# One transformer block on one core: clears move to ScalarE, the q and k projections become three float32r passes, and the timetable is rewritten

## The chip, the cores and the metric

The kernel runs on one core of a Trainium2 chip. The core has five engines that run their own instruction lists in order and meet at semaphores: TensorE (PE in the profile; its weight loads are listed apart as PEld), VectorE (DVE), ScalarE (ACT), GpSimd (POOL) and SyncE (SP, which here only issues DMAs). The metric is the device time of one execution in microseconds (us).

## What is computed

The reference, cut to what matters (16 sequences of 256 tokens, width 128, 16 heads of 8):

```python
mod = (_silu(L0_c) @ L0_wmod).reshape(16, 6, 1, -1)       # shift, scale, gate: one row per sequence
h = _layernorm(x) * (1 + ca) + sa
Q, K, V = h @ Wq, h @ Wk, h @ Wv                          # split into 16 heads of 8
Q, K = _rope(Q), _rope(K)
attn = softmax(causal(Q K^T / sqrt(8)))
x = x + ga * ((attn V) @ Wo)
h = _layernorm(x) * (1 + cb) + sb
# feed-forward in 4 x 1024 tokens... top 2 of 8 experts with a capacity, and 2 shared experts
y  = sum over kept experts of  comb * (silu(h Wg) * (h Wu)) Wd
sh = silu(h ws_gate) * (h ws_up) ws_down
x = x + gb * (y + sh)
```

All inputs and outputs are float32. float32r is float32 with fewer bits that TensorE multiplies in one pass; a product is kept accurate by splitting both factors into a float32r part ("hi") and the rest ("lo"), and adding hi*hi, hi*lo and lo*hi.

## The kernel before

**Tiling.** Attention runs over 16 batches b (one sequence of 256 tokens each), the feed-forward part over 8 groups i of 512 tokens (two batches). For a batch: two layer-norm tiles are turned by TensorE (`x_turn`), ScalarE applies scale and shift (`h1`, line 581), TensorE makes q, k and their pair-swapped copies in plain float32 with 256 columns per product (`qk.0`, `qk.1`, lines 985 and 986) and v (line 992). VectorE multiplies by the rope table (`rope.0`, `rope.1`, line 790), POOL adds the halves (`add`, 513), ScalarE and POOL split q and k into hi and lo (`hi` 608, `lo` 517).

**Through DRAM.** SP writes hi and lo to a scratch tensor (`put`, 348) and reads them back in the layout that the scores want: three loads of q (`get_q`, 359), twelve of k (`get_k`, 371), three more of k (`get_late`, 389). k goes block-diagonally by head into one of three buffers `k_apart[b % 3]`, whose other places must be zero. So each of these buffers is cleared once before its first load (POOL memsets, lines 442 and 451), and so are the four v buffers `v_ones` (line 483), which also hold columns of ones.

**Two rounds of scores.** For each batch TensorE computes the scores twice in 12 rounds: `max.0` to `max.11` (1008 adds the causal mask, 1010 the scores) for VectorE's row maxima (`dmax`, 798), then, after the negated maxima have been turned (`neg` 805, `m_turn` 1021, `m_copy` 614) and stored by four small DMAs into rows of q (`m_put`, 379), `exp.0` to `exp.11` (1040; the last four, 1044, use `q_late`, made by POOL, 479, and ScalarE, 634). ScalarE takes the exponential (624), POOL masks the triangles (`mask`, 524), TensorE multiplies by v (`values`, 1060), and the result goes through two turns and the output projection to `x1` (531). Two banks of PSUM (accumulators) serve the max rounds and two the exp rounds, so round r waits until round r-2 has been read.

**Feed-forward.** Router logits (1102), top 2, counts and weights come from VectorE and POOL (`rexp`, a power on POOL at line 547; `cum`, 556). Ten experts follow (`gu`: six products of 512 columns each, in float32r, 1123 to 1125; `down`, 1154, in plain float32). Gate and up weights are split into hi and lo in five parts while batches 5 to 9 run: a part is loaded by ScalarE's queue behind `on_copy` (line 660), copied to hi by ScalarE (651), and POOL subtracts behind `x1` (535). With the first part, after batch 4, goes the load of all down weights (654).

**Order.** No engine looks for work: each runs its stages in the order of a timetable, `ATTENTION` and `FEED` (a due time per stage, plus a period per batch or group) and `ONCE` (stages that run once). `stages_of` sorts the due times; only their order matters, and every stage waits on semaphores for its inputs. A stage that waits holds up all later stages of its engine.

Of the kernel before, what the change touches and what calls it, by code (L numbers as in the profile page):

```python
# [7 lines left out]
F32 = mybir.dt.float32  # L8
# [6 lines left out]
P = 128  # L15
# [30 lines left out]
ONCE = {  # L46
    "dve": """
        gate_sizes 33.03""",
    "pool": """
        clear_v.3 -16.68, clear_k.2 8.38, clear_v.0 21.22, ones_rows 25.85, clear_late 35.64,  # L50
        mask_rows 38.65, clear_k.1 40.42, feed_constants 42.60, clear_v.1 43.13, own_rows 48.53,
        clear_v.2 57.61""",
    "sp": """
        put_gates 24.08, load_gates 32.13""",
# [4 lines left out]
        x_turn 0.00, qk.0 3.34, qk.1 3.98, v 13.28, max.0 22.11, max.1 22.50, max.2 24.07, max.3 24.49,  # L59
        max.4 25.39, max.5 27.65, max.6 28.22, max.7 29.77, max.8 30.57, max.9 31.33, max.10 32.20,  # L60
        max.11 33.99, m_turn 36.76, exp.0 40.94, exp.1 41.97, exp.2 43.43, exp.3 43.79, exp.4 45.09,
        exp.5 46.41, exp.6 46.78, exp.7 48.07, exp.8 50.64, exp.9 51.40, exp.10 52.92, values.0 53.15,
        exp.11 53.85, values.1 54.11, values.2 54.30, values.3 55.27, values.4 56.24, o_turn 59.06,
        on_turn 62.03, wo 64.60""",
    "act": """
        h1 0.00, hi 6.58, v_copy 17.60, m_copy 36.03, late_act.1 38.60, aexp.0 40.15, aexp.1 41.32,
        aexp.2 41.70, aexp.3 42.70, aexp.4 42.82, late_act.0 43.03, aexp.5 44.41, aexp.6 47.88,
        aexp.7 49.73, aexp.8 50.40, aexp.9 51.23, aexp.10 52.14, aexp.11 52.42, o_copy 55.72,
        on_copy 61.35""",
    "dve": """  # L70
# [61 lines left out]
def block_kernel(nc, x, wqkv, wo, gate_w, wgu, wd, c, wmod, rope, out):  # L132
# [3 lines left out]
    with ExitStack() as ctx:  # L136
# [6 lines left out]
        def sem(name):  # L143
# [8 lines left out]
        wturn_sb = sb("wturn_sb", [P, 2 * D])  # L152
        wo_sb = sb("wo_sb", [P, D])
# [31 lines left out]
        h1T = sb("h1T", [P, S])  # L185
        turned = sb("turned", [P, 2, 2, S])
# [24 lines left out]
        h2_hi0 = sb("h2_hi0", [P, N], F32R)  # L211
        h2_lo0 = sb("h2_lo0", [P, N], F32R)
# [36 lines left out]
        max_ones = probs[NU - 1][0:2 * NG, :]  # L249
# [3 lines left out]
        c_loaded, wmod_loaded, weights_loaded, ffn_loaded, gates_loaded = (  # L253
            sem("c_loaded"), sem("wmod_loaded"), sem("weights_loaded"), sem("ffn_loaded"), sem("gates_loaded"))
# [950 lines left out]
```

## Time and profile before

| | us |
|---|---|
| three timed runs | 499.69, 501.04 (median), 501.99 |
| the profiled execution, its own time | 502.77 |
| its span from first to last instruction | 501.0 |
| TensorE busy in the span | 462.8 (92%) |
| GpSimd, VectorE, ScalarE busy | 366.5, 347.0, 242.7 |
| granted TensorE clock, mean | 0.955 |

A clock of 1.0 is 2.4 GHz and 0.5 is 1.2 GHz. TensorE's busy time counts a matmul's modelled length, and the matmuls overlap, so the distance between the starts of neighbouring matmuls is what one costs in a full stream. The profiled execution lies 1.73 us above the median of the timed runs.

### The profile page before, as it was taken

Reading aid. Unit: us, or ns where it says so; the run is one execution under the profiler, and the core shown is the slowest. Engines: PE = TensorE matmul, PEld = TensorE weight load, DVE = VectorE, ACT = ScalarE, POOL = GpSimd, SP = SyncE. Lnnn points to the kernel's source line nnn. Section 1 sums busy time; section 2 is a strip of 40 time slices with the busy share of each in tenths; the row PEclk is TensorE's granted clock in tenths of the full one; section 3 lists DMA queues with packets and bytes.
Section 4 is the critical chain, followed back from the end, with each engine's and each line's share of the span. In section 5 each row is a group of like instructions: output and inputs, shape, how many; then the busy total and the mean of one; then the engine's idle time right before and its main releaser. Section 6 shows DMA issues by size and latency. Waiting matters only on the chain.

```text
span 501.0 us, 8898 instructions
## 1 busy us (share of the span) xinstructions
PE 462.8 (92%) x2923; PEld 319.2 (64%) x2953; DVE 347.0 (69%) x786; ACT 242.7 (48%) x464; POOL 366.5 (73%) x400
## 2 busy tenths in 40 slices
PE   3547989999979999999999789999999999999996
PEld 2424756777747777667766547676767676666663
DVE  6768668888858888888778725857576666655431
ACT  1101646787738777668776725242333333333221
POOL 8585767777885889889686885977768686849453
PEclk9857789999989999999999959999999999999999
DMA  7153833243343443333430030131222323141430
GB/s 217 46 132 92 184 82 121 82 123 119 105 147 100 145 119 111 106 96 110 124 104 25 5 154 16 43 127 65 105 82 88 101 92 133 58 148 43 154 98 22
DMA packets 34806, 50.44 MB, mean 101 GB/s; under 512 B 4936, under 2 KB 29544, under 8 KB 33736
## 3 DMA queue, kind: packets, MB, share of 16 engines
q1 hardware_dynamic: 33896, 47.90, 30.2%
q10 hardware_dynamic: 864, 1.97, 1.4%
q8 instruction: 24, 0.39, 0.3%
q14 instruction: 22, 0.18, 0.1%
HBM read 38.30 MB, written 10.63 MB: 98 GB/s over the span
## 4 chain that ended last, share of the span: by engine, by line
PE 81%; DVE 3%; issue 2%; POOL 2%; ACT 1%; ACTq 0%; DVEq 0%; POOLq 0%
PE ps_b L1154 14%; PE ps_o L1060 10%; PE ps_s L1010 10%; PE ps_s L1123 7%; PE ps_s L1125 7%; PE ps_s L1124 7%; PE ps_s L1040 6%; PE ps_s L1008 5%; PE ps_s L1044 4%; PE ps_b L992 1%; PE ps_t L1073 1%; DVE mx L798 1%; PE ps_b L985 1%; PE ps_a L985 1%; PE ps_b L986 1%
## 5 line engine op out<-in xcount | busy, mean ns | idle before, releaser
L798 DVE TENSOR_REDUCE mx<-ps_s 128x2 f32<-128x512 f32 (+1 forms) x192 | 127.0, 686 | 41.3 <-PE ps_s L1010 38.3
L624 ACT ACTIVATE probs<-ps_s 128x512 f32<-128x512 f32 x192 | 112.9, 598 | 30.2 <-PE ps_s L1044 18.6
L934 DVE TENSOR_TENSOR v_ones<-turned,ps_s 128x512 f32<-128x512 f32 x80 | 54.6, 684 | 78.6 <-ACT turned L687 28.5
L524 POOL TENSOR_SCALAR_AFFINE_SELECT probs<-probs 128x512 f32<-128x512 f32 (+1 forms) x96 | 75.3, 796 | 44.9 <-ACT probs L624 44.8
L566 POOL TENSOR_TENSOR v_ones<-v_ones,k_apart 128x512 f32<-128x512 f32 x64 | 84.0, 1324 | 30.3 <-DVE v_ones L934 22.7
L1010 PE MATMUL ps_s<-k_apart,q_all 96*128 96x512 f32 x192 | 104.1, 546 | 0.0
L687 ACT ACTIVATE turned<-ps_s 128x512 f32<-128x512 f32 x80 | 47.8, 599 | 88.5 <-PE ps_s L1125 88.1
L1154 PE MATMUL ps_b<-v_ones,wd_sb 128*128 128x512 f32 x160 | 80.4, 596 | 0.2 <-POOL v_ones L566 0.2
L1008 PE MATMUL ps_s<-mask_q,ident_b 128*128 128x256 bf16 (+1 forms) x162 | 51.7, 319 | 14.3 <-POOL mask_q L447 6.2
L547 POOL TENSOR_TENSOR ex<-euler,ldif 128x32 f32<-128x32 f32 x8 | 43.4, 5431 | 24.7 <-DVE ldif L862 24.7
L1060 PE MATMUL ps_o<-probs,v_ones 128*32 128x128 f32 (+1 forms) x1024 | 57.8, 345 | 0.4 <-POOL probs L524 0.4
L1040 PE MATMUL ps_s<-q_all,k_apart 104*128 104x256 f32 x256 | 56.0, 303 | 0.3 <-ACT probs L624 0.2
L479 POOL TENSOR_SCALAR q_late<-q_all,own 104x512 fp32r<-104x512 f32 x32 | 50.0, 1574 | 6.9 <-DMA q_all<-mT 6.2
L1040 PEld LDWEIGHTS ps_s<-q_all,k_apart 104*128 104x128 f32 x256 | 45.7, 196 | 5.5 <-ACT probs L624 0.6
L1008 PEld LDWEIGHTS ps_s<-mask_q,ident_b 128*128 128x128 bf16 x192 | 19.2, 100 | 42.9 <-issue 19.4
L1123 PE MATMUL ps_s<-gates_mid,wgu_hi 128*128 128x512 f32 x80 | 44.6, 558 | 0.0
L1123 PE MATMUL ps_s<-h_hi,wgu_hi 128*128 128x512 f32 x80 | 44.1, 551 | 0.0
L1010 PEld LDWEIGHTS ps_s<-k_apart,q_all 96*128 96x128 f32 x192 | 40.7, 212 | 0.4
L1060 PEld LDWEIGHTS ps_o<-probs,v_ones 128*32 128x32 f32 x1024 | 25.4, 111 | 22.0 <-issue 16.8
L634 ACT ACTIVATE q_late<-q_all,own 104x512 fp32r<-104x512 f32 x32 | 23.0, 718 | 30.5 <-DMA q_all<-mT 30.5
L1154 PEld LDWEIGHTS ps_b<-v_ones,wd_sb 128*128 128x128 f32 x160 | 27.8, 189 | 10.6 <-issue 5.3
L1044 PE MATMUL ps_s<-q_late,k_late 104*128 104x512 f32 x64 | 31.5, 500 | 1.7 <-POOL q_late L479 1.7
(159 smaller groups left out, 809.3 us busy)
## 6 DMA issues: line engine op xcount, KB each, us to landing
k_apart<-comb_rows SPq DMA_DIRECT2D x8, 2048.0 KB, 7.0
qk_rows<-hilo SPq DMA_DIRECT2D x16, 512.0 KB, 2.8
q_all<-qk_rows SPq DMA_DIRECT2D x48, 128.0 KB, 2.9
k_apart<-qk_rows SPq DMA_DIRECT2D x192, 32.0 KB
k_late<-qk_rows SPq DMA_DIRECT2D x48, 64.0 KB, 2.2
out<-x_all SPq DMA_DIRECT2D x8, 256.0 KB, 2.4
q_all<-mT SPq DMA_DIRECT2D x64, 8.0 KB
gates_ends<-in_wgu ACTq DMA_DIRECT2D x3, 256.0 KB, 3.9
```

The lines of the kernel that those rows point to most:

```text
L524: g.affine_select(out=v, in_=v, compare_op=ALU.is_ge, fill=0.0, base=0, pattern=[[0, NA if u < NG else 2 * NA], [1, P]], channel_multiplie ...
L566: g.tensor_tensor(h, h, w.rearrange("i (t e p) -> i e t p", t=T, e=E)[:, k - NSH], ALU.mult).then_inc(hid_weighed, 1)
L624: s.activation(probs[u][:, 512 * half:512 * half + 512], ps_s[2 + r % 2][:, :], ACT.Exp, scale=SCALE).then_inc(exp_done, 1)
L798: v.reduce_max(mx[:, 1 if heads == 2 else 0, NG * a + head:NG * a + head + heads], ps_s[r % 2][:, :].rearrange("p (g q) -> p g q", g=heads ...
L934: v.tensor_tensor(hid[(NX * i + k) % NH], silu[k % 2], ps_s[2 * (k % 2) + 1][:, :], ALU.mult).then_inc(hid_ready, 1)
L1008: mm(view[:, :, keys - P:keys], ident_b[:, :], mask_q[:, 0:heads, :], start=True, stop=False, skip_group_check=True)
L1010: mm(view[:, :, :], q_all[b % NQ][0:KS, a, P * t:P * t + P], k_apart[b % NQ][0:KS, a, head:head + heads, 0:keys], start=False, stop=True, ...
L1040: ins = mm(bank[:, S * m:S * m + S], k_apart[b % NQ][0:KM, a, g, 0:P], q_all[b % NQ][0:KM, a, :], start=m == 0, stop=m == 1, skip_group_ch ...
L1044: ins = mm(bank[:, :], k_late[b % NQ][0:KM, a, :], q_late[b % NL][0:KM, a, :, :].rearrange("k g q -> k (g q)"), start=True, stop=True)
L1060: ins = mm(ps_o[W * a:W * a + W, row:row + w], v_ones[b % NV][:, t, NG * a + g, :], probs[NG + a // 2 if t else u][:, at:at + w], start=u ...
L1123: mm(bank, w_hi, h2_hi[i % 2][:, :], start=True, stop=False)
L1154: mm(ps_b[:, :], wd_sb[:, k * D:k * D + D], hid[(NX * i + k) % NH], start=k == 0, stop=k == NX - 1, skip_group_check=True).then_inc(down_d ...
```

## The change

1. **Clears.** The zeros come no longer from POOL memsets but from ScalarE, which copies a small zeroed tile over each buffer (`clear_k`, `clear_v`); POOL only writes the ones (`ones_v`). The first one stands in front of everything but the first activation, the others are in the timetable.
2. **q and k projections.** Each plain float32 product becomes three float32r products of the same 256 columns (`split_product`). This needs the weights split once (two copies on ScalarE, two subtractions on VectorE) and, for each batch, `h1_high` (ScalarE, 128x256) and `h1_low` (VectorE, 128x256) between `h1` and `qk.0`.
3. **Loads.** For batch 0 the q loads and four k loads are issued by ScalarE (`get_first`), the other eight by SP. The ones rows of `k_apart` are put at times of their own (`put_ones`), no longer behind `get_k`. The wait for all small weights is split in two.
4. **Weight splitting.** The five parts have stages of their own (`w_load`, `w_high`, `w_low`), spread over batches 0 to 9, with one buffer in place of two. The load of the down weights (`load_down`) moves to the start.
5. **Memory.** Some tiles share space with others (`on`, `onT`, `gated`, `h2_hi`, `h2_lo`).
6. **Timetable.** All due times are new.

```diff
+    "act": """
+        clear_v.0 -30.31, load_down 4.61, clear_k.2 10.83, clear_v.3 23.55, clear_v.2 25.89,
+        get_first 26.03, clear_v.1 28.87, clear_k.1 29.00, w_load.0 45.73, w_high.0 73.90, w_load.1 112.27,
...
-            g.memset(k_apart[0][:, :, :, :].bitcast(F32), 0.0).then_inc(k_clear[0], 1)
             rstd_of(0)
...
-            def clear_k(_, n):
-                g.memset(k_apart[n][:, :, :, :].bitcast(F32), 0.0).then_inc(k_clear[n], 1)
...
+            def clear_k(_, n):
+                s.activation(k_apart[n][:, :, :, :].rearrange("p a g q -> p (a g) q"),
+                             zeros.unsqueeze(1).to_broadcast([P, NA * NG, S]), ACT.Copy).then_inc(k_clear[n], 1)
...
+            clear_k(0, 0)
+            act.wait_ge(qkv_loaded, 16 * 2)
+            s.activation(wqk_hi[:, 0, :], wqkv_sb[:, 0:2 * D], ACT.Copy).then_inc(wqk_hi_done, 1)
+            act.wait_ge(wturn_ready, 2)
+            s.activation(wqk_hi[:, 1, :], wturn_sb[:, :], ACT.Copy).then_inc(wqk_hi_done, 1)
...
+            def h1_high(b):
+                act.wait_ge(h1_copied, b + 1)
+                if b > 0:
+                    act.wait_ge(qk_ready, 2 * b)
+                s.activation(h1_hi[:, :], h1T[:, :], ACT.Copy).then_inc(h1_hi_done, 1)
...
+            def h1_low(b):
+                dve.wait_ge(h1_hi_done, b + 1)
+                if b > 0:
+                    dve.wait_ge(qk_ready, 2 * b)
+                v.tensor_tensor(h1_lo[:, :], h1T[:, :], h1_hi[:, :].bitcast(F32), ALU.subtract).then_inc(h1_lo_done, 1)
...
+            def split_product(dst, w_hi, w_lo, x_hi, x_lo):
...
+                mm(dst, w_hi, x_hi, start=True, stop=False)
+                mm(dst, w_hi, x_lo, start=False, stop=False)
+                return mm(dst, w_lo, x_hi, start=False, stop=True)
...
             def qk_project(b, j):
                 bank = (ps_b, ps_a)[j]
-                pe.wait_ge(h1_copied, b + 1)
+                pe.wait_ge(h1_lo_done, b + 1)
...
-                mm(bank[:, 0:S], wqkv_sb[:, D * j:D * j + D], h1T[:, :], start=True, stop=True)
-                mm(bank[:, S:2 * S], wturn_sb[:, D * j:D * j + D], h1T[:, :], start=True, stop=True
-                   ).then_inc(qk_ready, 1)
+                for o in range(2):
+                    w_hi, w_lo = wqk_hi[:, o, D * j:D * j + D], wqk_lo[:, o, D * j:D * j + D]
+                    ins = split_product(bank[:, S * o:S * o + S], w_hi, w_lo, h1_hi[:, :], h1_lo[:, :])
+                ins.then_inc(qk_ready, 1)
...
+            def w_load(_, part):
+                if part:
+                    act.wait_ge(w_lo_done, part)
+                else:
+                    act.wait_ge(mod_ready, 1)
+                s.dma_start(h2T, wgu[:, columns(part)]).then_inc(w_loaded, 16)
```

Three places show what the new timetable makes of it. First ScalarE at the start. Before, it did this between the first `h1` (L581) and the second `v_copy` (L601):

```order
L581 ACTIVATE h1T<-ps_a,mod 128x256
L608 ACTIVATE hilo<-qk 128x512
L581 ACTIVATE h1T<-ps_a,mod 128x256
L601 ACTIVATE v_ones<-ps_b 128x16x8 x2
L608 ACTIVATE hilo<-qk 128x512
L581 ACTIVATE h1T<-ps_a,mod 128x256
```

Now, from the `h1` of batch 1 (L604) on, with clears (L594 of v, L590 of k), DMA issues and `h1_high` (L620):

```order
L604 ACTIVATE h1T<-ps_a,mod 128x256
L620 ACTIVATE h_hi<-h1T 128x256
L594 ACTIVATE v_ones<-probs 128x1024 x2
L644 DMA q_all<-qk_rows 32x4x256 x3
L648 DMA k_apart<-qk_rows 8x4x256 x4
L637 ACTIVATE hilo<-qk 128x512
L594 ACTIVATE v_ones<-probs 128x1024
L630 ACTIVATE v_ones<-ps_b 128x16x8 x2
L590 ACTIVATE k_apart<-probs 128x4096
L604 ACTIVATE h1T<-ps_a,mod 128x256
L620 ACTIVATE h_hi<-h1T 128x256
```

Behind the second `h1` now stand two clears, the seven loads of batch 0, a third clear of v, the copy of v, and the clear of batch 1's k buffer, all ahead of batch 2's `h1`.

Second TensorE where the maxima of batch 0 are turned (`m_turn`). Before, it did this from `max.11` of batch 0 on:

```order
L1008 MATMUL ps_s<-mask_q,ident_b 128x512
L1010 MATMUL ps_s<-k_apart,q_all 128x512
L985 MATMUL ps_b<-h1T,wqkv_sb 128x256
L986 MATMUL ps_b<-h1T,wturn_sb 128x256
L985 MATMUL ps_a<-h1T,wqkv_sb 128x256
L986 MATMUL ps_a<-h1T,wturn_sb 128x256
L1021 MATMUL ps_t<-ident,neg_mx 32x128 x2
L1008 MATMUL ps_s<-mask_q,ident_b 128x2x128
```

Now, from the same `max.11` of batch 0 (L1073 and L1075 are the rounds, L1057 is v, L1086 is `m_turn`):

```order
L1073 MATMUL ps_s<-mask_q,ident_b 128x512
L1075 MATMUL ps_s<-k_apart,q_all 128x512
L1057 MATMUL ps_b<-wqkv_sb,h1T 128x128 x2
L1073 MATMUL ps_s<-mask_q,ident_b 128x2x128
L1075 MATMUL ps_s<-k_apart,q_all 128x512
L1086 MATMUL ps_t<-ident,neg_mx 32x128 x2
```

The projections of batch 2 have gone up among the max rounds, and v of batch 2 and the first max round of batch 1 now stand ahead of the turn.

Third POOL where attention ends. Before, from the first four masks of batch 14 (L524) to `q_late` of batch 15 (L479):

```order
L524 AFFINE_SELECT probs<-probs 128x4x128 x4
L428 TENSOR_SCALAR ve<-mv 128x4
L430 TENSOR_TENSOR rstd<-ve,minus_half 128x4
L524 AFFINE_SELECT probs<-probs 128x1024 x2
L547 TENSOR_TENSOR ex<-euler,ldif 128x32
L556 TENSOR_TENSOR past<-past,sel_b 128x8 x4
L479 TENSOR_SCALAR q_late<-q_all,own 104x4x128 x2
```

Now the same stretch (L531 are the masks, L554 is the power, L486 is `q_late`):

```order
L531 AFFINE_SELECT probs<-probs 128x4x128 x3
L554 TENSOR_TENSOR ex<-euler,ldif 128x32
L531 AFFINE_SELECT probs<-probs 128x4x128
L531 AFFINE_SELECT probs<-probs 128x1024 x2
L563 TENSOR_TENSOR past<-past,sel_b 128x8 x4
L439 TENSOR_SCALAR ve<-mv 128x4
L441 TENSOR_TENSOR rstd<-ve,minus_half 128x4
L486 TENSOR_SCALAR q_late<-q_all,own 104x4x128 x2
```

The power of the first router now stands between the third and the fourth mask of batch 14.

## Rows read from the trace of the kernel before

**Rows 1.** Windows: start:end, length, busy us (instructions) per engine, PEclk, DMA share, GB/s.

```profile
0.00:34.00 34.00, 13.71 (x41) 9.89 (x42) 24.17 (x52) 4.43 (x8) 24.61 (x39) 0.83 0.46 125
141.70:161.70 20.00, 17.48 (x143) 11.65 (x145) 13.84 (x27) 11.73 (x24) 12.79 (x14) 0.91 0.38 104
161.70:251.50 89.80, 89.80 (x796) 64.72 (x807) 75.80 (x153) 66.24 (x131) 76.04 (x82) 1.00 0.39 113
278.00:300.00 22.00, 17.64 (x141) 9.83 (x141) 9.90 (x39) 10.38 (x20) 19.61 (x20) 0.77 0.20 78
300.00:491.00 191.00, 190.78 (x805) 130.57 (x798) 114.72 (x307) 64.58 (x117) 133.02 (x115) 1.00 0.24 90
```

**Rows 2.** Timeline, first 13 us: start us, length, engine, line, output<-inputs, count.

```profile
1.98 3.51 POOL L442 MEMSET k_apart<- 128x4096 f32 x1
2.69 2.88 DVE L750 TENSOR_SCALAR gates_ends<-gates_ends 16x128 f32<-16x128 f32 x1 [2.69 <-ACT gates_ends L578]
8.96 3.97 DVE L763 COPY turned<-rope_sb 128x128 f32<-128x128 f32 x4
```

**Rows 3.** Timeline, 22 to 35 us: batch 0 from `put` to the first max round.

```profile
22.10 0.34 SPq L348 DMA_DIRECT2D qk_rows<-hilo  x1
...
25.54 1.08 POOL L495 TENSOR_SCALAR_AFFINE_SELECT probs<-probs 8x1024 f32<-8x1024 f32 x1
...
26.11 4.07 SPq L371 DMA_DIRECT2D k_apart<-qk_rows  x12
...
33.22 0.65 POOL L447 TENSOR_SCALAR_AFFINE_SELECT mask_q<-mask_q 128x512 bf16<-128x512 bf16 x1
...
34.01 0.37 PE L1008 MATMUL ps_s<-mask_q,ident_b 128*128 128x256 bf16 x1 [6.21 <-POOL mask_q L447]
```

**Rows 4.** Timeline of TensorE, 45 to 52 us: `m_turn` and `exp.0` of batch 0.

```profile
46.22 0.38 PE L1021 MATMUL ps_t<-ident,neg_mx 128*32 128x128 f32 x2
...
51.55 0.63 PE L1040 MATMUL ps_s<-q_all,k_apart 104*128 104x256 f32 x2
```

**Rows 5.** Timeline of TensorE in a full stream: float32 products, then float32r ones.

```profile
203.72 0.60 PE L985 MATMUL ps_a<-h1T,wqkv_sb 128*128 128x256 f32 x2
...
204.58 0.38 PE L1021 MATMUL ps_t<-ident,neg_mx 128*32 128x128 f32 x2
...
210.41 0.40 PE L1040 MATMUL ps_s<-q_all,k_apart 104*128 104x256 f32 x2
210.66 0.28 PE L1008 MATMUL ps_s<-mask_q,ident_b 128*128 128x256 bf16 x1
```

**Rows 6.** Groups by line and shape: count, busy us, mean ns.

```profile
L1040 PEld LDWEIGHTS ps_s<-q_all,k_apart 104*128 104x128 f32 x256 | 45.7, 196 | 5.5 <-ACT probs L624 0.6 <-DMA q_all<-mT 0.4
L647 ACT ACTIVATE onT<-ps_t 128x256 f32<-128x256 f32 x16 | 6.1, 379 | 1.7 <-PE ps_t L1079 1.7
L924 DVE TENSOR_TENSOR h_lo<-wmod_sb,h_hi 128x512 fp32r<-128x512 f32 x4 | 2.9, 733 | 0.0
L479 POOL TENSOR_SCALAR q_late<-q_all,own 104x512 fp32r<-104x512 f32 x32 | 50.0, 1574 | 6.9 <-DMA q_all<-mT 6.2
```

**Rows 7.** Timeline of SP's queue; last the page's DMA issues (us to landing).

```profile
205.40 2.98 SPq L379 DMA_DIRECT2D q_all<-mT  x4
209.30 0.35 SPq L348 DMA_DIRECT2D qk_rows<-hilo  x1
...
213.29 4.07 SPq L371 DMA_DIRECT2D k_apart<-qk_rows  x12
...
k_late<-qk_rows SPq DMA_DIRECT2D x48, 64.0 KB, 2.2
```

**Rows 8.** Timeline around the stall behind the load of the down weights.

```profile
135.84 0.38 ACTq L654 DMA_DIRECT2D wd_sb<-in_wd  x1
...
144.69 0.27 PE L1008 MATMUL ps_s<-mask_q,ident_b 128*128 128x256 bf16 x1 [2.52 <-issue]
```

**Rows 9.** Timeline of POOL at the end of attention.

```profile
281.71 5.43 POOL L547 TENSOR_TENSOR ex<-euler,ldif 128x32 f32<-128x32 f32 x1
```

More of the change, by code:

```diff
@@ L58 @@
     "pe": """
[L59 to L63, printed above, removed]
@@ L64 @@
-        on_turn 62.03, wo 64.60""",
+        x_turn 0.00, qk.0 3.36, qk.1 6.24, v 10.03, max.0 28.13, max.1 28.38, max.2 29.00, max.3 30.13,
+        max.4 31.21, max.5 32.49, max.6 32.90, max.7 35.12, max.8 35.95, max.9 36.82, max.10 40.52,
+        max.11 40.75, m_turn 44.18, exp.0 49.21, exp.1 49.85, exp.2 51.71, exp.3 52.61, exp.4 53.60,
+        exp.5 55.34, exp.6 57.25, exp.7 58.03, values.0 58.17, exp.8 59.69, exp.9 59.79, values.1 60.45,
+        exp.10 61.11, values.2 62.38, exp.11 63.13, values.3 64.72, values.4 66.30, o_turn 70.12,
@@ L65 @@
+        on_turn 73.04, wo 74.13""",
     "act": """
[L66 to L69, printed above, removed]
+        h1 0.00, h1_high 0.95, hi 11.15, v_copy 12.93, m_copy 44.19, late_act.1 49.01, aexp.0 50.95,
+        aexp.1 51.10, aexp.2 51.66, aexp.3 52.04, aexp.4 54.74, aexp.5 55.61, late_act.0 56.04,
@@ L77 @@
+        mask.2 70.64, mask.3 72.62, mask.4 74.75, mask.5 75.20, x1 95.74""",
     "sp": """
-        put 0.00, get_q 0.30, get_k 11.43, get_late 13.80, m_put 30.50""",
+        put 0.00, get_q 0.74, get_k 3.23, get_late 8.93, m_put 25.10""",
 }
@@ L486, in clear_v @@
                     for t in range(NT):
-                        g.memset(pair[:, t, :, o, 16 * o + DK:16 * o + 2 * DK], 1.0).then_inc(v_clear[n], 1)
+                        g.memset(pair[:, t, :, o, 16 * o + DK:16 * o + 2 * DK], 1.0).then_inc(v_ready_ones[n], 1)
             def ones_rows(_):
@@ L608, in hi, with get_first @@
                 s.activation(hilo[:, 0, :, :], qk[:, :, :], ACT.Copy).then_inc(hi_done, 1)
+            def get_first(_):
+                act.wait_ge(qk_stored, 16)
+                rows = qk_rows[0].rearrange("(a r) (s j) q -> r a s j q", a=NA, s=2)
+                for slot, lo in enumerate((0, 0, 1)):
+                    s.dma_start(q_all[0][W * slot:W * slot + W, :, :].bitcast(F32), rows[:, :, lo, 0, :]
+                                ).then_inc(q_loaded[0], 16)
+                for g in range(NG):
+                    at = 2 * W + DK * g
+                    s.dma_start(k_apart[0][at:at + DK, :, g, :].bitcast(F32), rows[DK * g:DK * g + DK, :, 0, 1, :]
+                                ).then_inc(k_loaded[0], 16)
             def m_copy(b):
@@ L755, in _ @@
             norm(0)
[L756 removed]
+            dve.wait_ge(qkv_loaded, 16 * 2)
             pairs = wqkv_sb[:, 0:2 * D].rearrange("p (n o) -> p n o", o=2)
@@ L941, in final @@
                                 ).then_inc(out_ready, 1)
-            run("dve", {"gate_sizes": gate_sizes, "stats": stats, "norm": norm, "rope": rope_turn, "dmax": row_max, "neg": neg,
+            run("dve", {"gate_sizes": gate_sizes, "h1_low": h1_low, "stats": stats, "norm": norm, "rope": rope_turn, "dmax": row_max, "neg": neg,
                         "onorm": onorm, "gated": gated_of, "stats2": stats2, "norm2": norm2, "route": route,
```

167 lines of the change are left out of this document (88 added, 79 removed).

## Prediction

> **What bounds the kernel now.** I read the table of windows first, because the mean (TensorE 92% busy) hides stages with different limits. From 161.7 to 251.5 us and in the feed-forward part from 300 to 491, TensorE is busy all the time (89.80 of 89.80 and 190.78 of 191.00), at full clock [rows 1]. What lies between the starts of its matmuls there is what the kernel pays. The first window holds six batches, 14.98 us each. The losses are elsewhere: the start, where TensorE works 13.71 us of 34; the stretch from 141.7 to 161.7, busy 17.48 of 20.00 at a clock of 0.91; and the passage from attention to feed-forward, 278 to 300, busy 17.64 of 22.00 at 0.77 [rows 1]. I then read the timeline of each.
>
> At the start two VectorE operations look absurdly long: a 16x128 operation takes 2.88 us, a group of four small copies 3.97. A GpSimd memset of 128x4096 runs beside the first, begins 0.71 us ahead of it and ends 0.08 before it (1.98 + 3.51 = 5.49 against 2.69 + 2.88 = 5.57) [rows 2]. VectorE was held. Batch 0 then goes through DRAM: `put` at 22.10, twelve k loads from 26.11 to 30.18, and its first max round at 34.01, which had waited 6.21 us, in the end for `mask_q`, written by GpSimd until 33.87; the ones rows that GpSimd writes end at 26.62 [rows 3]. `m_turn` of batch 0 follows at 46.22 and `exp.0` at 51.55 [rows 4]. From there on the exp rounds run too and TensorE fills up.
>
> **Start-up: -4.5 us, bounds -7 and +0.5.** *The chain to `put`.* The memsets held VectorE for 2.88 and 3.97, for work that would need a few tenths; the second hold, some 3.5 too long, stands in front of the rope products. Added on the chain: `h1_high` at 0.38 (a 256-column ScalarE operation), `h1_low` at 0.37 (half of 733 ns for 512 columns) and two subtractions that split the weights, 0.7 [rows 6]; that leaves -2.0. GpSimd's three writes of ones (1.08 each) [rows 3] now stand ahead of batch 0's `add`, in time that its memsets used to fill; I let 0.4 of them reach it. The ScalarE clear ahead of the first `h1` has 4096 columns, and no row has such an operation: the nearest is 0.379 us for 256 [rows 6]. If all of that went by the column it would take 6.1, if half were fixed 3.4. I take 4 to 5, and as it needs no input I let it run while the first loads and layer norms do, at nothing; uncovered it costs up to 5, and +0.5 remains. So `put` of batch 0 falls 1.6 earlier, at 20.5.
>
> *From `put` to `max.0`.* SP's loads began 4.0 after `put` [rows 3]; it now issues eight of them at 0.34 each while ScalarE's queue takes the seven others, so the last issue is at 20.5 + 4.0 + 2.7 = 27.2 or sooner. The mask on GpSimd no longer waits behind a memset. I put `max.0` at 28.7, 1.5 behind the last issue and 5.3 earlier than before.
>
> *What is given back.* ScalarE clears batch 1's k buffer last, behind the seven issues, two more clears of v (about 1 us each by the column) and `v_copy`: 27.2 + 3 or so + 4 to 5 for the clear, about 35. Batch 1's twelve k loads wait for it, and so does `h1` of batch 2, queued behind it on ScalarE. On TensorE v of batch 2 and `max.0` of batch 1 now stand ahead of `m_turn` of batch 0; those k rows are there 7 us after the clear (4 for twelve issues, 2 to 3 to land), about 42.3. So `m_turn` falls at 42.5 to 44.5, 1.7 to 3.7 before 46.22, and `exp.0` 5.3 later (46.22 to 51.55 [rows 4]). TensorE has by then done some 1.8 us of work (v, a turn, max rounds) that came later before, which counts as gained. Together 3.5 to 5.5; I take 4.5. The bounds: 5.3 and the 1.8 both kept, 7; or an uncovered clear, +0.5.
>
> **Projections: -2.6 us, bounds +7.5 and -5.** In a full stream one projection (q or k) and its pair-swapped copy, two float32 products each as the trace records them, take 0.86 from start to start (203.72 to 204.58), and a batch has two: 1.72. Two float32r products of 256 columns start 0.25 apart (210.41 to 210.66) [rows 5], so twelve passes cost 1.50. That is 0.22 a batch, and 12 of 16 batches run where TensorE is the bound: 2.6. For the better end I let all twelve start 0.11 apart, 0.4 a batch saved, about 5. If each pass paid its weight load in full, 196 ns [rows 6], twelve would cost 2.35, 0.63 more per batch, +7.5 for twelve.
>
> A page speaks for that price: the Trainium skill, "TensorE: Matmul & The Clock Gate", section "LDWEIGHTS (loading the stationary operand)", gives columns divided by 1.2 in ns, 107 for 128 columns, and the section "Back-to-back issue gap" 256 columns at about 109 ns; not overlapped, twelve passes would be an estimate of 2.6 us, and the projections would lose 0.9 a batch. The trace disagrees: with 196 ns for a load the starts still lie 0.125 apart [rows 5, 6], so loads are covered.
>
> **Stall behind the down weights: -4.2 us, bounds 0 and -4.2.** At 135.84 ScalarE issues 640 KB of down weights; at 144.69 a max round starts after 2.52 us in which nothing on the engines is named as the releaser ("issue"): it waited for its k rows, which the same transfers delayed [rows 8]. Besides the idle time, the clock of 0.91 over 17.48 busy us costs 1.6. Together about 4.1 to 4.2. The load now goes at the start, where no k row is under way; the 256 KB parts go singly, and such lone parts lie in the window from 161.7 on, which has no gap at all [rows 1].
>
> **Passage to feed-forward: 0, bounds -3 and +3.** Its loss is 4.36 idle and 17.64 x 0.23 = 4.1 of clock, 8.4 in all [rows 1]. The power on GpSimd (5.43 us) [rows 9] now stands between masks 3 and 4 of batch 14, which makes `values` wait 1 to 1.5 us there; but it frees the router sooner, and `q_late` of batch 15 stands where it did. I find no net sign.
>
> **What costs nothing, and its cover.** Per batch ScalarE gets 0.38 more (66.24 of 89.80 busy) and VectorE 0.37 more (75.80 of 89.80) [rows 1]; both have 2.3 us or more a batch free ((89.80 - 75.80) / 6). The weight splitting on ScalarE, VectorE and GpSimd lies in the same idle time. Tiles that share space add waits, whose other side is long over.
>
> **Sum.** -4.5 - 2.6 - 4.2 + 0 = -11.3. Against the profiled execution's 502.77 that is 491.5; its 1.73 above the median leaves **490**.
>
> **The rivals.**
> *VectorE takes TensorE's place.* A cycle then has 12.6 us of VectorE work (75.80 / 6), 13.0 with `h1_low`. If `h1_low`, which reads two tiles in SBUF, is held by GpSimd as the first operations of [rows 2] were, by up to the 1.57 us of a `q_late` [rows 6], VectorE needs 14.6, as much as TensorE's new 14.76, and with its small waits the cycle stays at 14.98 or near. Then the 2.6 goes, and part of the start, whose layer norms go through VectorE: 493 to 498. For it speaks that VectorE was held in [rows 2]; against, that those were not such operations, and that one hit per batch fits into 2 us. The Trainium skill, "SBUF — State Buffer", section "SBUF: two separate sides", says that VectorE and GpSimd share a port pair as an exclusive lock for a whole instruction, and that an operation with two SBUF inputs is blocked by a GpSimd operation that reads SBUF; the trace agrees for the memsets (2.88 us), and by that rule `h1_low` would wait.
>
> *The passes are not cheaper.* The 7.5 us worse and the 2.6 not gained undo most: about 500, no change. The rows on covered loads speak against it.
>
> *The start gives everything back and the cycle too:* only the stall's 4.2 stays, 496 to 500.
>
> *Slower: SP's loop becomes the bound.* In the new steady order `max.0` of a batch stands ahead of the previous `m_turn`. So a ring closes: `max.0`, turn (0.35 later), `m_put` 0.82 after that, 2.98 long, `put`, k loads 3.99 later whose last is issued 3.73 after the first, and landing, for which 2.2 is the nearest row [rows 5, 7]: 14.1 us. That is under 14.76, by 0.7. If loads land later, as in [rows 8], it sets the cycle; above 15.9 us for all twelve batches the 11.3 is gone, and at 16.5 the kernel ends near 511. For it speaks the small slack; against, that the stall of [rows 8] had 640 KB beside it.
>
> **How the numbers follow.** The forecast case, three gains within 485 to 495: 0.55. VectorE, 493 to 498: 0.16. Better, under 485 (the passage gains 3, the start 7): 0.08. Passes not cheaper: 0.04; start and cycle given back: 0.07. SP's loop: 0.10, nearly all above 503.5. A measurement of this kernel tells about 0.5% (2.5 us) from no change, so "same" is 498.5 to 503.5: the passes (0.04), half of the start (0.03) and 0.03 of the other cases' upper ends. Faster 0.80, same 0.10, slower 0.10. The range reaches from 481 (start 7, projections 5 and a passage gain near 2 taken together are rarer still) to 500, which leaves SP's loop out (0.10) and a few hundredths at either end.
>
> **What would show it.** Right: VectorE's first operations at a few tenths; `put` near 20.5, `max.0` near 29, `m_turn` at 42.5 to 44.5, `exp.0` at 48 to 50; the six products of a half 0.12 to 0.13 apart; a cycle of 14.7 to 14.8; no idle near 142; the passage's loss at 8. Wrong: a first clear that ends behind the layer norms, `m_turn` at 46 again, a cycle of 15 or more, with VectorE filled (then `h1_low` longer than 0.4) or TensorE idle ahead of `max.0` (then SP's loop).

## The result, and the profile after

The changed kernel takes 497.23 us (median of 6 runs, 496.57 to 497.68), the kernel before in the same comparison 501.51 (6 runs, 499.69 to 502.57). The ratio is 0.9933, 95% interval 0.9905 to 0.9961: faster, by 0.7%, where 490 (2.2%) was forecast. The profiled execution has a span of 495.6 us, 5.4 below that of before; but the trace of before is of an execution (502.77) slower than all six of these, so 1 to 2 us of a difference between two traces can be scatter. One execution below, of run 8 (502.3 us), fell into a slower state of the chip and is left out of its ratio, though not of its median.

The same windows as in [rows 1], of the kernel after (the third still holds about six batches; the last is cut at 486, since feed-forward now ends sooner):

```profile
0.00:34.00 34.00, 16.41 (x62) 12.71 (x64) 18.75 (x57) 20.08 (x21) 18.76 (x63) 1.00 0.57 162
141.70:161.70 20.00, 18.43 (x163) 12.01 (x165) 18.31 (x34) 13.64 (x30) 16.01 (x18) 1.00 0.26 80
161.70:251.50 89.80, 88.91 (x812) 62.34 (x820) 77.48 (x150) 65.33 (x132) 70.95 (x77) 1.00 0.36 107
278.00:300.00 22.00, 18.23 (x185) 11.81 (x185) 12.21 (x44) 15.72 (x29) 19.53 (x20) 1.00 0.26 99
300.00:486.00 186.00, 186.00 (x746) 127.36 (x745) 107.61 (x303) 60.06 (x112) 131.59 (x119) 1.00 0.24 90
```

The stage that was full before has gaps now (88.91 of 89.80). The passage at 278 to 300 idles nearly as long (3.77 us) but keeps the clock at 1.00 (0.77 before). To place the gain, follow the start of the output projection (`wo`) of a batch on TensorE:

| start of `wo`, us | before | after | difference |
|---|---|---|---|
| batch 3 | 122.47 | 124.09 | +1.62 |
| batch 5 (behind the stall at 142) | 156.52 | 155.99 | -0.53 |
| batch 13 | 275.90 | 275.92 | +0.02 |
| end of the span | 501.0 | 495.6 | -5.4 |

By these two traces the three gains forecast (start, projections, stall) add up to nothing by batch 13, and the whole gain lies behind it, where none was forecast.

The timeline of the start, of after:

```profile
2.71 3.60 ACT L590 ACTIVATE k_apart<-probs 128x4096 fp32r<-128x4096 f32 x1
2.83 0.21 DVE L795 TENSOR_SCALAR gates_ends<-gates_ends 16x128 f32<-16x128 f32 x1 [1.65 <-ACT gates_ends L585]
...
19.58 0.34 SPq L359 DMA_DIRECT2D qk_rows<-hilo  x1
...
30.14 0.37 PE L1073 MATMUL ps_s<-mask_q,ident_b 128*128 128x256 bf16 x1 [4.16 <-DMA k_apart<-qk_rows]
30.43 1.46 POOL L462 MEMSET k_late<- 128x512 f32 x3
30.91 3.62 ACT L590 ACTIVATE k_apart<-probs 128x4096 fp32r<-128x4096 f32 x1
31.02 1.26 SPq L400 DMA_DIRECT2D k_late<-qk_rows  x3
32.38 0.38 SPq L359 DMA_DIRECT2D qk_rows<-hilo  x1
35.13 1.25 SPq L372 DMA_DIRECT2D q_all<-qk_rows  x3
...
44.83 0.37 PE L1073 MATMUL ps_s<-mask_q,ident_b 128*128 128x256 bf16 x1 [3.45 <-DMA k_apart<-qk_rows]
45.43 0.63 PE L1086 MATMUL ps_t<-ident,neg_mx 128*32 128x128 f32 x2
...
49.31 0.39 SPq L359 DMA_DIRECT2D qk_rows<-hilo  x1
50.22 0.78 SPq L353 DMA_DIRECT2D gates_mid<-gate_rows  x1
...
63.52 0.37 PE L1073 MATMUL ps_s<-mask_q,ident_b 128*128 128x256 bf16 x1 [5.58 <-issue]
```

What was to be gained at first is gained: VectorE's first operation takes 0.21 us (2.88), `put` of batch 0 comes at 19.58 (22.10), its first max round at 30.14 (34.01). Then each step waits for a DMA: batch 1's `put` (32.38) stands on SP behind loads that wait for GpSimd's clearing of `k_late` (30.43 to 31.89); batch 1's first max round waits 3.45 us and holds up `m_turn` of batch 0 (45.43); batch 2's rows are loaded while 1 MB of gate rows is under way, and its first max round waits 5.58 us. Neither of these two chains is new: in the kernel before, `put` of batch 1 (34.26) stood behind the same loads of `k_late`, and the gate rows (issued from 50.94) ahead of batch 2's loads. The change moved neither.

The timelines of VectorE, GpSimd and TensorE in two cycles of after:

```profile
157.75 1.61 DVE L768 TENSOR_SCALAR xn<-x_all,mv,rstd 128x128 f32<-128x128 f32 x2
158.00 1.27 POOL L524 TENSOR_TENSOR hilo<-qk,hilo 128x512 fp32r<-128x512 f32 x1
159.28 2.69 DVE L853 TENSOR_REDUCE mx<-ps_s 128x2 f32<-128x512 f32 x4
160.06 0.58 PE L1075 MATMUL ps_s<-k_apart,q_all 96*128 96x512 f32 x1 [0.73 <-DVE mx L853]
...
187.75 0.66 DVE L768 TENSOR_SCALAR xn<-x_all,mv,rstd 128x128 f32<-128x128 f32 x2
```

The pair `xn` takes 0.66 us where only the end of a mask runs beside it on GpSimd, and 1.61 beside GpSimd's `lo`. It stands ahead of the maxima, and the max round at 160.06 waits 0.73 us for VectorE; four cycles have such a wait (0.84, 0.84, 0.73 and 0.73 us). In the kernel before, the pair was as long (beside GpSimd's `add`) and stood ahead of the maxima too:

```profile
175.45 1.62 DVE L724 TENSOR_SCALAR xn<-x_all,mv,rstd 128x128 f32<-128x128 f32 x2
...
177.85 2.07 DVE L798 TENSOR_REDUCE mx<-ps_s 128x2 f32<-128x512 f32 x3
```

There no max round between 161.7 and 251.5 us waited for it: TensorE had more of `values` to do between the first max rounds (the third started 2.52 us behind the first, at 178.61 and 176.09; in the cycle above 2.39 with the wait, 1.66 without).

### The profile page after: what moved, and what is told of

It is laid out like the page before. It is cut to its first block, busy times and chain, and to the rows that moved or that the text cites. A ratio compares the mean times of both kernels' runs of the same rounds, so it can differ in the third digit from the quotient of the medians.

```text
span 495.6 us, 9098 instructions
## 1 busy us (share of the span) xinstructions
PE 456.0 (92%) x2987; PEld 311.4 (63%) x3017; DVE 344.6 (70%) x805; ACT 259.3 (52%) x489; POOL 352.3 (71%) x393
## 4 chain that ended last, share of the span: by engine, by line
PE 80%; DVE 6%; DMA 4%; POOL 4%; SPq 2%; issue 2%; ACT 1%; ACTq 0%; DVEq 0%; POOLq 0%
PE ps_b L1214 14%; PE ps_o L1125 9%; PE ps_s L1075 9%; PE ps_s L1034 8%; PE ps_s L1036 8%; PE ps_s L1035 8%; PE ps_s L1105 5%; PE ps_s L1073 4%; PE ps_s L1109 3%; DMA q_all<-qk_rows 2%; DVE xn L768 2%; DVE mx L853 1%; PE ps_t L1138 1%; DMA qk_rows<-hilo 1%; PE ps_a L1169 1%
## 5 line engine op out<-in xcount | busy, mean ns | idle before, releaser
L665 ACT ACTIVATE probs<-ps_s 128x512 f32<-128x512 f32 x192 | 108.6, 593 | 41.4 <-PE ps_s L1105 19.4
L531 POOL TENSOR_SCALAR_AFFINE_SELECT probs<-probs 128x512 f32<-128x512 f32 (+1 forms) x96 | 75.1, 794 | 42.3 <-ACT probs L665 41.6
L1075 PE MATMUL ps_s<-k_apart,q_all 96*128 96x512 f32 x192 | 101.3, 541 | 3.5 <-DVE mx L853 3.3
L1214 PE MATMUL ps_b<-v_ones,wd_sb 128*128 128x512 f32 x160 | 76.5, 592 | 0.0
L1073 PE MATMUL ps_s<-mask_q,ident_b 128*128 128x256 bf16 (+1 forms) x162 | 51.2, 316 | 14.6 <-DMA k_apart<-qk_rows 7.6
L486 POOL TENSOR_SCALAR q_late<-q_all,own 104x512 fp32r<-104x512 f32 x32 | 50.5, 1588 | 6.3 <-DMA q_all<-mT 6.3
L1073 PEld LDWEIGHTS ps_s<-mask_q,ident_b 128*128 128x128 bf16 x192 | 19.1, 99 | 54.4 <-issue 26.7
L1105 PE MATMUL ps_s<-q_all,k_apart 104*128 104x256 f32 x256 | 47.6, 289 | 1.4 <-DMA q_all<-mT 0.9
L554 POOL TENSOR_TENSOR ex<-euler,ldif 128x32 f32<-128x32 f32 x8 | 43.5, 5438 | 7.2 <-DVE ldif L917 7.2
L1105 PEld LDWEIGHTS ps_s<-q_all,k_apart 104*128 104x128 f32 x256 | 40.3, 190 | 4.8 <-DMA q_all<-mT 1.7
L1075 PEld LDWEIGHTS ps_s<-k_apart,q_all 96*128 96x128 f32 x192 | 40.3, 210 | 0.5
L1034 PE MATMUL ps_s<-gates_mid,wgu_hi 128*128 128x512 f32 x80 | 39.5, 494 | 0.0
L1034 PE MATMUL ps_s<-hilo,wgu_hi 128*128 128x512 f32 x80 | 38.4, 480 | 0.0
L1125 PEld LDWEIGHTS ps_o<-probs,v_ones 128*32 128x32 f32 x1024 | 23.3, 109 | 19.6 <-issue 12.5
L1036 PE MATMUL ps_s<-gates_mid,wgu_lo 128*128 128x512 f32 x80 | 31.6, 395 | 0.0
L1036 PE MATMUL ps_s<-hilo,wgu_lo 128*128 128x512 f32 x80 | 31.6, 395 | 0.0
```

Of the source, the lines that this page charges most:

```text
L531: g.affine_select(out=v, in_=v, compare_op=ALU.is_ge, fill=0.0, base=0, pattern=[[0, NA if u < NG else 2 * NA], [1, P]], channel_multiplie ...
L665: s.activation(probs[u][:, 512 * half:512 * half + 512], ps_s[2 + r % 2][:, :], ACT.Exp, scale=SCALE).then_inc(exp_done, 1)
L1034: mm(dst, w_hi, x_hi, start=True, stop=False)
L1036: return mm(dst, w_lo, x_hi, start=False, stop=True)
L1073: mm(view[:, :, keys - P:keys], ident_b[:, :], mask_q[:, 0:heads, :], start=True, stop=False, skip_group_check=True)
L1075: mm(view[:, :, :], q_all[b % NQ][0:KS, a, P * t:P * t + P], k_apart[b % NQ][0:KS, a, head:head + heads, 0:keys], start=False, stop=True, ...
```

## The experiments

Each kernel was timed beside the kernel before on one chip, and the chips differ between groups of runs, so the ratios to before are compared first; "after" below is the changed kernel's 0.9933 and its 497.23.

**1. Plain float32 products in the changed kernel** (`on` and `onT` move to other space, since the unsplit weights are needed now).

```diff
-                for o in range(2):
-                    w_hi, w_lo = wqk_hi[:, o, D * j:D * j + D], wqk_lo[:, o, D * j:D * j + D]
-                    ins = split_product(bank[:, S * o:S * o + S], w_hi, w_lo, h1_hi[:, :], h1_lo[:, :])
+                for o, weights in enumerate((wqkv_sb, wturn_sb)):
+                    ins = mm(bank[:, S * o:S * o + S], weights[:, D * j:D * j + D], h1T[:, :], start=True, stop=True)
```

> The changed kernel with its q and k products put back to plain float32 (h1 times the unsplit weights); the splitting of h1 and of the weights still runs, so only TensorE's price changes. If twelve float32r passes save 0.22 us a batch, as predicted, this loses it: +2.6, about 499.8. If the float32 products cost 1.54 a batch in a full stream, as the distances from start to start in the trace of before add up to, and the twelve passes 1.50, as those of after do, it is 0.04 x 12 = +0.5, about 497.7, and the cycle from one turn of the maxima to the next stays at 14.9.

Measured 503.7 (0.48% above before, interval 0.19 to 0.76%), so 6 us more than after. The second theory falls: its 1.54 us left out that a float32 product also pushes back the matmul behind it. The size was above both theories, in a stream full of other waits; run 12 prices it in a stream with fewer.

**2. The load of the down weights early, alone in the kernel before** (the line moved from the first weight part to behind the first `h1`).

> The kernel before with one edit: the 640 KB load of the down weights is issued behind the first h1 on ScalarE and no longer with the first weight part. If that load alone made the stall at 142 us, the cycle that took 19.14 us falls to about 15 and the time by 4, to 497.5 (501.5 for before). If the 256 KB part that is issued in the same place is enough to delay the k rows, the cycle keeps 2 us or more of it and the gain is 2 or less.

498.35 (501.13 for before in this group), ratio 0.992 (0.989 to 0.995): 4.0 us less by the ratio, 2.5 to 5.5 by its interval (the medians differ by 2.8). The window of the stall, of this kernel:

```profile
141.70:161.70 20.00, 20.00 (x195) 14.23 (x195) 16.74 (x36) 14.15 (x28) 16.79 (x18) 1.00 0.39 119
```

No idle time is left, at full clock; before, 17.48 of 20.00 at 0.91 [rows 1]. The distance from the turn of batch 6 to that of batch 7 falls from 19.14 to 14.95, though the 256 KB part is still issued there (at 134.20). The 640 KB load was the cause, and 4.2 the right price.

**3. The first router's power back behind the masks of batch 14** (one due time on GpSimd).

> The changed kernel with one stage moved back: GpSimd's power of the first router stands again behind the last mask of batch 14, as before. If the early power is what shortened the passage to feed-forward (8.4 us lost before, 4.4 or so now), this gives it back: the granted clock falls there again and the time rises by 3.5 to 4.5, to about 501. If the passage gains from the other moves, nothing changes: 497.

502.98, ratio 1.0022 (0.9997 to 1.0047): 0.9% above after's ratio, 4.5 us, and 5.2 in the spans (500.8 against 495.6). GpSimd's rows of after, then of this kernel:

```profile
274.93 5.46 POOL L554 TENSOR_TENSOR ex<-euler,ldif 128x32 f32<-128x32 f32 x1
...
285.52 3.13 POOL L486 TENSOR_SCALAR q_late<-q_all,own 104x512 fp32r<-104x512 f32 x2
```

```profile
281.54 5.46 POOL L557 TENSOR_TENSOR ex<-euler,ldif 128x32 f32<-128x32 f32 x1
...
289.44 3.11 POOL L489 TENSOR_SCALAR q_late<-q_all,own 104x512 fp32r<-104x512 f32 x2
```

This kernel's window, its longest wait on TensorE there (the first product of the router's counts), and the two waits of the kernel before behind its power (the counts, and the late exp rounds of batch 15):

```profile
278.00:300.00 22.00, 16.01 (x117) 10.57 (x118) 8.49 (x29) 12.56 (x24) 17.31 (x18) 0.69 0.17 63
```

```profile
288.06 0.21 PE L1181 MATMUL ps_a<-sel_b,before_b 128*128 128x32 bf16 x1 [3.91 <-POOL past L566]
```

```profile
288.19 0.19 PE L1111 MATMUL ps_a<-sel_b,before_b 128*128 128x32 bf16 x1 [1.33 <-POOL past L556]
...
291.61 1.19 PE L1044 MATMUL ps_s<-q_late,k_late 104*128 104x512 f32 x2 [1.69 <-POOL q_late L479]
```

In after the power runs 6.6 us earlier, in time that GpSimd spent waiting. With it, the router's counts come earlier, and `q_late` of batch 15 is ready 3.9 us earlier. TensorE then waits for neither: its idle time there comes in pieces of at most 1.11 us, and the granted clock stays at 1.00. With the power late, TensorE waits 3.91 us for the counts (not for `q_late`), and the clock over the window is 0.69. By the spans this one place is nearly the whole gain of the change, 5.2 of 5.4 us; counted from `wo` of batch 13 to the end it is all of it (225.1 us before, 219.7 after, 225.6 here).

**4. The normalisation behind the first two maxima** (`norm` of batches 3 to 15, due 13.84 to 14.44).

> The changed kernel with VectorE's normalisation of batches 3 to 15 moved behind the first two maxima of the batch that is running. If four cycles of 15.7 to 15.9 us are long because the normalisation, held up 1.0 us by a GpSimd operation beside it, stands ahead of those maxima, and TensorE's third max round waits for them, the cycles fall to 14.9 to 15.0 and the time by 3 to 3.5, to about 494. If something else makes them long, or the x_turn that follows comes too late, no change or a loss: 497 to 499.

495.62, ratio 0.9873 (0.9844 to 0.9903): 0.6% below after, 3.0 us, as much as the four waits add up to (3.14). The same place as above, in this kernel:

```profile
157.63 1.29 DVE L856 TENSOR_REDUCE mx<-ps_s 128x2 f32<-128x512 f32 x2 [0.41 <-PE ps_s L1078]
158.83 0.59 DVE L771 TENSOR_SCALAR xn<-x_all,mv,rstd 128x128 f32<-128x128 f32 x2
...
158.70 0.58 PE L1078 MATMUL ps_s<-k_apart,q_all 96*128 96x512 f32 x1
```

The max round no longer waits, and the distances from turn to turn, 15.94, 15.79, 15.68 and 15.84 in four cycles of after, are 15.09, 14.92, 14.91 and 14.93.

**5 to 8. The start, one move at a time,** in the changed kernel (a pair of lines for each of 5, 6, 7 and 8):

```diff
-clear_late 47.26
+clear_late 14.80
-put_gates 20.44, load_gates 32.51
+put_gates 0.50, load_gates 4.00
-clear_k.1 29.00
+clear_k.1 10.90
-m_turn 44.18
+m_turn 44.12
```

> The changed kernel with GpSimd's clearing of the three k_late buffers moved from behind batch 1's lo to the idle time near 10 us. In the changed kernel SP's loads into the first of these buffers wait for that clearing until 31.0, and batch 1's put stands behind them (32.4). If that wait holds up the start, put of batch 1 falls to about 30, the first max round of batch 1 from 44.8 to about 42.5, and the time by 2, to 495. If the later loads wait for something else anyway, no change: 497.

> The changed kernel with the writing and the 1 MB of reloading of the gate rows moved ahead, to behind batch 0's put and behind the second ones rows (near 26 us), away from batch 2's q and k loads. If these transfers are what makes batch 2's first max round wait 5.6 us at 63.5, the wait falls to 2 or 2.5 and the time by 3, to 494. If the k rows are late for their late put (49.3) alone, the wait stays at 5 and the time at 497.

> The changed kernel with ScalarE's clear of batch 1's k buffer moved from 30.9 us, behind the loads of batch 0, into the idle time at 13.6. The prediction named this late clear as what gives the start back. If so, the first max round of batch 1 (44.8) comes 1 to 2 us sooner and the time falls by 1 to 2, to 495 or 496. If the k loads of batch 1 wait for its put (32.4, in DRAM at 35.1) and not for the clear (over at 34.5), it changes nothing: 497.

> The changed kernel with m_turn of every batch moved one place up on TensorE, ahead of the next batch's first max round. If that order is what delays the start, as the prediction had it, batch 0's turn comes at about 42.6 in place of 45.4, batch 2's put 2 us sooner, and the time falls by 2, to 495. If the stall at batch 2 stays as long because the gate rows are under way, less than 1; and if in the full stream the turn then waits for VectorE, the cycles grow by the 0.2 to 0.5 that it waits and nothing is gained: 497 to 500.

`max.0` in the table is the start of its product of scores, 0.02 us behind that of the mask:

| run | us | ratio to before | `max.0` of batch 1 | `max.0` of batch 2 | `wo` of batch 3 |
|---|---|---|---|---|---|
| after | 497.23 | 0.9933 (0.9905 to 0.9961) | 44.85 | 63.54 | 124.09 |
| 5, `k_late` cleared early | 495.73 | 0.9903 (0.9872 to 0.9934) | 42.84 | 62.81 | 122.97 |
| 6, gate rows early | 496.63 | 0.9916 (0.9889 to 0.9943) | 47.60 | 62.77 | 123.42 |
| 7, `clear_k.1` early | 498.23 | 0.9960 (0.9935 to 0.9985) | 45.22 | 63.22 | 124.05 |
| 8, `m_turn` first | 495.86 | 0.9907 (0.9880 to 0.9934) | 44.47 | 61.91 | 121.76 |

Run 7 rejects the prediction's reason: with the late clear gone, nothing starts earlier. Runs 5 and 8 move the step they aim at (42.84; the turn of batch 0 at 42.02) by what was expected, but batch 2 still starts within 1.7 us of its old time, and in the time the intervals overlap with after's. In run 6 the wait at batch 2 falls to 1.96 us, as its first theory had it, but batch 1 comes 2.75 later: the collision only moved. Its rows:

```profile
26.18 1.85 SPq L353 DMA_DIRECT2D gates_mid<-gate_rows  x1
...
32.17 0.38 SPq L359 DMA_DIRECT2D qk_rows<-hilo  x1
37.78 1.25 SPq L372 DMA_DIRECT2D q_all<-qk_rows  x3
...
47.58 0.37 PE L1073 MATMUL ps_s<-mask_q,ident_b 128*128 128x256 bf16 x1 [5.98 <-DMA k_apart<-qk_rows]
```

Beside the gate rows batch 1's `put` needs 5.6 us until its rows can be loaded, 2.75 in after (32.38 to 35.13). Each wait removed alone uncovers the next.

**9. The passes alone, in the kernel before** (`h1_high` behind `h1`, `h1_low` behind `gated`, `qk.0` from due 3.34 to 3.50).

> The kernel before with the q and k projections alone changed to three float32r passes: h1_high right behind h1 on ScalarE, h1_low on VectorE behind gated, qk.0 one place later on TensorE so that it need not wait for them; clears, loads and timetable stay (four tiles share space). If the passes cost what the prediction priced them at, the cycles of 14.91 us fall to 14.6 or 14.7 and the time by 2.6 to 4, to 497.5 (501 for before). If the old float32 products cost no more than the passes do in this order (1.54 against 1.50 us a batch by the distances from start to start), the cycles stay at 14.9 and the time at 500.5 or more, with the longer chain at the start.

509.33, ratio 1.0169 (1.0135 to 1.0203): far above the first theory, and most cycles are 15.2 to 15.6 us, longer than either theory had them. The first max round of batch 0 comes 4.5 us later (38.53). A late exp round of this kernel:

```profile
204.49 0.40 PE L1067 MATMUL ps_s<-q_late,k_late 104*128 104x512 f32 x1
205.54 0.50 PE L1067 MATMUL ps_s<-q_late,k_late 104*128 104x512 f32 x1 [0.65 <-ACT probs L633]
```

`h1_high` stands ahead of ScalarE's exponentials there, and with `qk.0` moved nothing lies between two exp rounds, so TensorE waits 0.65 us. The run says nothing of the passes' price; it says that in the old timetable their splitting is not free.

**10. All of it together:** the moves of 4, 5 and 8, and the gate rows in three loads (`load_gates.0` due 41, `.1` 73, `.2` 105).

> The changed kernel with four moves: VectorE's normalisation behind the first two maxima (3 us), the clearing of k_late early (1.5), m_turn ahead of the next batch's first max round (1 to 2), and the gate rows loaded in three parts behind the late k loads of batches 2, 4 and 6, so that no k row waits for more than one part. If the late start and the held VectorE are separate losses and the stall at batch 2 (5.6 us) comes from the gate rows once put is earlier, all of it adds up: 488 to 490. If the start is held by something behind all of these (batch 2's put), it is the 3 and 1.5 alone: 492.5 to 494.

488.42, ratio 0.9754 (0.9722 to 0.9786): the first theory. `max.0` of batch 2 starts at 56.94 (63.54), `wo` of batch 3 at 116.11, 8.0 us before after's: more than runs 5, 6 (with another place for the gate rows) and 8 gave one by one: 1.1, 0.7 and 2.3. Its cycles are 15.21 us, though.

**11. The same with `m_turn` ahead for batches 0 and 1 only, and 12. that with float32 products.**

> The kernel with the four moves (488.4 us), with m_turn ahead of the next batch's first max round for batches 0 and 1 only. With all turns moved its cycles were 15.21 us, 0.3 longer than the 14.92 of the kernel in which only the normalisation was moved. If the moved turn costs that in the full stream (12 cycles of it), the cycles fall to 14.9 and the time by 3 to 3.5, to 485. If the cycles are longer for the earlier start (other phases of the same waits), they stay at 15.2 and the time at 488.

> The same kernel with the q and k products of plain float32, the splitting still running, so that the passes are priced in a stream without the waits that lengthened the first such run. If the passes save 0.3 us a batch in this order of TensorE, as the shortest cycles of that run say (15.24 against 14.92), the cycles are 15.2 and the time 4 above the other kernel's, 489. If the 6.5 us of that run were the price of the products, it is 491 or more; if the products cost the same, as the sums of the distances in the kernel before say, 485.5.

Run 11: 487.9, ratio 0.9736 (0.9708 to 0.9764). The shortest cycles fall to 14.91, as its first theory had it, but the median falls by 0.5 alone, inside the interval, as the second had it. The span of its profile is 3.5 us shorter (483.4 from 486.9), but that is the fastest of its six executions (485.12), so the 3 us are not shown in the time. It has the lowest median here, 2.6% below before. Run 12: 491.28, ratio 0.9806 (0.9774 to 0.9838), 0.7% or 3.4 us above run 11; its shortest cycles are 15.22 to 15.25. TensorE's rows around one projection, first of run 12, then of run 11:

```profile
204.76 0.59 PE L1053 MATMUL ps_b<-h1T,wqkv_sb 128*128 128x256 f32 x2
205.19 0.59 PE L1053 MATMUL ps_b<-h1T,wturn_sb 128*128 128x256 f32 x2
205.44 0.58 PE L1107 MATMUL ps_s<-q_all,k_apart 104*128 104x256 f32 x2
205.90 0.59 PE L1077 MATMUL ps_s<-k_apart,q_all 96*128 96x512 f32 x1
```

```profile
199.15 0.28 PE L1037 MATMUL ps_b<-h_hi,wqk_hi 128*128 128x256 f32 x1
199.27 0.28 PE L1038 MATMUL ps_b<-h_lo,wqk_hi 128*128 128x256 f32 x1
...
199.86 0.40 PE L1108 MATMUL ps_s<-q_all,k_apart 104*128 104x256 f32 x2
200.13 0.59 PE L1078 MATMUL ps_s<-k_apart,q_all 96*128 96x512 f32 x1
```

To the start of the exp round behind, float32 takes 0.68 us and six passes 0.71: equal. To the round after that it is 1.14 against 0.98. The saving of 0.16 per projection, 0.32 per batch, shows one matmul later.

## Why the prediction was wrong

**Start-up (-4.5): the step that failed most.** The part up to the first max round held: memsets gone, ScalarE's clears covered (3.6 us each, 4 to 5 assumed), `put` even 0.9 earlier than forecast. The first max round came 1.4 later than forecast (30.14): the last k load was issued 1.9 earlier than in the sum (25.3 for 27.2; SP's loads began 2.7 behind `put`, since the 4.0 assumed still held the three q loads), but its rows were awaited until 4.9 us behind that issue, where the prediction had put 1.5. Then the prediction named one thing as given back, the late clear of batch 1's buffer; run 7 shows that it costs nothing. What held the later batches is a chain on SP that the prediction did not follow: loads of `k_late` in front of batch 1's `put`, `m_turn` behind a max round, batch 2's `put` behind that, and the gate rows beside its loads. So `m_turn` of batch 0 came at 45.43 (42.5 to 44.5 forecast), `put` of batch 2 only 1.25 earlier than before (49.31 and 50.56), and at batch 3 the start had lost 1.6 by the two traces instead of gaining 4.5. Run 10 shows the gain to be there when all these waits go at once: 6.4 at batch 3 (116.11 and 122.47).

**Projections (-2.6): the price was right, the place was not.** The passes save 0.32 us a batch (0.22 forecast; 3.4 us in the time by run 12). But the cycle did not shorten: 14.91 at best before, 14.92 after. With float32 the new order of TensorE costs 15.24, so it loses as much as the passes save. By the distances from start to start, `values` rose from 3.20 to 3.33 us a batch (a group of 16 became two of 8), `wo` from 0.44 to 0.54, `x_turn` and `m_turn` from 0.14 to 0.22 each: 0.39 in all. Other groups fell (exp rounds from 2.23 to 2.12), so this is not a full account, and that these rose because work of different kinds now alternates more often is argued from these rows, not tested.

**"What costs nothing": the cover failed.** VectorE was to have 2.3 us a batch free, and the rival asked whether `h1_low` would be held. It is (median 0.63 us, forecast 0.37), but the loss came from `xn`, an old operation. GpSimd held it in the kernel before as well, in the same place, at no cost; the new order of TensorE wants the maxima sooner, and so the same hold now makes it wait. Free time in the mean did not help: what counted was one operation held 1 us at the wrong place. Run 4 prices it at 3 us. The Trainium skill, "SBUF — State Buffer", section "SBUF: two separate sides", has the rule, an exclusive lock on a shared port pair for a whole instruction; the trace agrees (0.66 against 1.61 us for the pair), and the prediction applied it to the new operation alone.

**Stall (-4.2): right.** Run 2 measures 4.0, and 4.2 by the cycle; after, the distance from the turn of batch 6 to that of batch 7 fell by 3.35 (19.14 to 15.79), since that cycle also holds a wait behind `xn` of 0.84; without it, in run 4, it takes 14.92.

**Passage (0): wrong by 5.** The prediction weighed a wait of `values` behind the early power (1 to 1.5 us) against a router freed sooner, and called it even. The wait of `values` was 0.53, and the other side had no price: two of TensorE's waits there, for the counts (1.33) and for `q_late` (1.69), stood behind the power. It held that `q_late` of batch 15 stood where it did; in GpSimd's order it does, but with the power out of the chain ahead of it, it starts at 285.52 (288.24 before). With these waits went the lost clock, 4.1 of the 8.4 us counted there. Run 3 takes back 4.5 to 5.2 by moving one stage. That the total came out faster at all is luck: the gain was not among those forecast, and without it (run 3) the kernel is no faster than before.

**The rivals.** None came true as written. By its number the result lies in "the start gives everything back and the cycle too" (496 to 500), and both of those parts did happen; but the stall's 4.2 was used up by them as well, and the passage's 5 stands in its place, so the number agrees by chance. The first rival had the right lock on the wrong operation (`xn`, not `h1_low`). The passes are cheaper: they start 0.12 us apart, with weight loads of 0.21 us covered, and run 12 has 0.32 us a batch. SP's loop does not set the cycle (run 4 has 14.92 with that order).

## What to carry to other kernels

Remove the waits at a start together before judging any of them: one by one they moved batch 3 by 0.7 to 2.3 us and the time by no more than could be told from scatter, together they moved batch 3 by 8. When an order is rewritten, look for old operations that stand ahead of something that has become urgent, and take their length from the rows in which they run beside another engine, not from their mean. A stage moved out of a chain ahead of an idle stretch can be worth more than the idle time that goes with it: between run 3 and after the window from 278 to 300 lost 2.2 us of idle time, and the time 4.5 to 5.2, since the granted clock differed as well (0.69 and 1.00).

## What the runs showed of the hardware that was not expected

- Loads on two queues were issued faster (the last at 25.3 us rather than 30.2) but their rows were not there before 30.14, 4.9 us behind the last issue. Why is not shown.
- The recorded distance from a float32 matmul's start to the next start understates it: part of its cost appears behind the matmul that follows (0.46 us against 0.27 for the same exp round, runs 12 and 11). So the distance between neighbouring starts, which is taken for the cost of a matmul ahead of the prediction, has to be summed over the matmul behind as well.
- TensorE idled nearly as long in the passage (3.77 us against 4.36), in pieces of at most 1.11 us, and kept its full clock; before, with idle times of 1.33 and 1.69, it fell to 0.77 over the window. In the same window the profiles of runs 1 and 4 to 8, all with the power early, have 0.92 to 1.00; run 6, with no wait above 0.66 us there, is one of those at 0.92, so the length of the pieces alone does not decide.
